# Rounding the second expert matrices by one transfer a chunk instead of two

**Profile.** One profiled execution on the slowest core, in us unless ns is written; L12 is line 12 of the kernel. 1 busy time (PEld: TensorE's weight loads), 2 busy tenths in 40 slices (PEclk: granted clock), 3 DMA queues, 4 the chain that ended last, 5 costly groups with the idle time before them and its releaser, 6 DMA issues.

```text
span 1125.6 us, 20995 instructions; the slowest of 8 cores (1101.5 to 1125.6 us)
## 1 busy us (share of the span) xinstructions
PE 975.4 (87%) x6352; PEld 524.4 (47%) x6471; DVE 503.8 (45%) x1186; ACT 529.3 (47%) x877; POOL 317.1 (28%) x423
## 2 busy tenths in 40 slices
PE   3988979899989999979912799999999999999990
PEld 1455545556555655545501344444444444444440
DVE  3566656567656767676757222020202020202353
ACT  2566656666766677668855312212121312131352
POOL 1123334444543442212100243030312121231144
PEclk9999999999998999999955799999999999999995
DMA  9986977986896676326876989999898989893893
GB/s 247 166 160 149 159 160 152 189 175 154 151 187 163 162 166 152 113 104 200 279 263 241 237 216 195 228 193 227 173 233 160 236 158 248 151 298 98 293 359 148
DMA packets 48602, 217.92 MB, mean 194 GB/s; under 512 B 6141, under 2 KB 6141, under 8 KB 39152
## 3 DMA queue, kind: packets, MB, share of 16 engines
q0 software_dynamic: 23728, 101.43, 50.7%
q1 hardware_dynamic: 24768, 115.15, 29.6%
HBM read 219.50 MB, written 67.11 MB: 255 GB/s over the span
## 4 chain that ended last, share of the span: by engine, by line
PE 68%; DMA 13%; issue 6%; DVE 5%; POOL 3%; ACT 3%; DVEq 0%; SPq 0%; POOLq 0%; ACTq 0%; another core or an unknown queue 0%
PE ps L1426 19%; PE ps L1402 19%; PE ps L518 9%; DMA w<-AR 6%; DMA AR<-w 5%; PE ps L563 4%; PE ps L1028 3%; PE ps L595 2%; PE ps L798 2%; PE ps L788 1%; PE ps L1338 1%; DVE AR L1234 1%; DMA AR<-hsT 1%; PE ps L892 1%; PE ps L939 1%
## 5 line engine op out<-in xcount | busy, mean ns | idle before, releaser
L1402 PE MATMUL ps<-AR 128*128 128x512 bf16 x1000 | 226.8, 382 | 2.8 <-ACT AR L1505 1.7
L1426 PE MATMUL ps<-AR 128*128 128x512 bf16 x969 | 217.6, 379 | 3.0 <-ACT AR L1541 1.8
L518 PE MATMUL ps<-AR 128*128 128x512 bf16 x753 | 180.0, 381 | 1.3 <-issue 0.4
L1541 ACT ACTIVATE AR<-ps 128x512 bf16<-128x512 f32 x128 | 76.1, 597 | 164.6 <-PE ps L1402 154.3
L1426 PEld LDWEIGHTS ps<-AR 128*128 128x128 bf16 x992 | 95.4, 98 | 111.6 <-issue 2.2
L1402 PEld LDWEIGHTS ps<-AR 128*128 128x128 bf16 x1024 | 93.8, 98 | 111.7 <-issue 5.0
L1505 ACT ACTIVATE AR<-ps 128x1024 bf16<-128x1024 bf16 x32 | 32.8, 1024 | 171.4 <-PE ps L1338 171.4
L518 PEld LDWEIGHTS ps<-AR 128*128 128x128 bf16 x768 | 71.8, 98 | 73.0 <-issue 3.1
L1462 DVE TENSOR_SCALAR AR<-ps,gcol 128x512 f32<-128x512 f32 x48 | 33.8, 746 | 147.4 <-PE ps L1426 147.4
L1584 POOL DMA_INDIRECT accd<-AR,idxc x24 | 38.1, 1586 | 155.3 <-DVE AR L1462 104.4
L552 DVE CAST AR<-ps 128x512 bf16<-128x512 f32 x96 | 65.8, 685 | 30.3 <-PE ps L518 30.1
(11 more groups left out here) (184 smaller groups left out, 1512.6 us busy)
## 6 DMA issues: line engine op xcount, KB each, us to landing
AR<-w POOLq DMA_DIRECT2D x56, 512.0 KB, 7.4
w<-AR SPq DMA_DIRECT2D x56, 512.0 KB, 4.3
AR<-w POOLq DMA_DIRECT2D x28, 1024.0 KB, 20.4
AR<-w SPq DMA_DIRECT2D x28, 1024.0 KB
AR<-w SPq DMA_DIRECT2D x8, 2048.0 KB, 15.6
AR<-hs SPq DMA_DIRECT2D x16, 512.0 KB, 5.9
accd<-AR SPq DMA_DIRECT2D x16, 512.0 KB, 3.2
AR<-accd SPq DMA_DIRECT2D x16, 512.0 KB, 9.3
```

The costliest lines, as they stand in the source:

```text
L518: mm = T.matmul(ps[:, 0:512], w[:, kk, 128 * (i % 2):128 * (i % 2 + 1)], g.hs_fm[b][:, 512 * kk:512 * (kk + 1)], start=(kk == 0), stop=(kk ...
L1402: mm = T.matmul(ps[:, 0:512], w1[:, kk, 128 * (m % 4):128 * (m % 4 + 1)], xe[:, KTOP * kk:KTOP * (kk + 1)], start=(kk == 0), stop=(kk == 7))
L1426: mm = T.matmul(pss[nh][:, 0:512], g.h_fm[kk][:, 128 * tm:128 * (tm + 1)], w2[:, kk % 4, 512 * nh:512 * (nh + 1)], start=(kk == 0), stop=( ...
L1541: A.activation(out=g.h_fm[m], in_=g.PS[(24 * e + m) % 6][:, 0:512], func=AF.Silu).then_inc(g.a_f1.sem, g.a_f1.up(e, m))
```

**Old kernel.**

| what | value |
|---|---|
| median time of 3 runs | 1122.25 us (1121.57 to 1123.71) |
| time of the profiled execution | 1127.13 us |
| its span on the slowest core (core 6) | 1125.6 us |
| span of the fastest core (core 1) | 1101.5 us |
| TensorE busy with matmuls | 975.4 us (87%) |
| GpSimd busy | 317.1 us (28%) |
| queue of GpSimd's transfers, share of the 16 DMA engines | 50.7% |
| queue of SyncE's transfers, share of the 16 DMA engines | 29.6% |

**Reference program.**

```python
x = layernorm(x + attention(x, Wq, Wk, Wv, ...))
# inside the mixture of experts:
G, I  = top_k(softmax(x @ choice_w.T) per expert, 512)
h     = silu(einsum('bekd,edf->bekf', x[I], w1))        # w1: 8 x 1024 x 2048
x_mlp = einsum('bekf,efd->bekd', h, w2)                 # w2: 8 x 2048 x 1024
x = layernorm(x + scatter_add(I, G * x_mlp))
```

**Patch.** Each chunk is moved by a single transfer that GpSimd issues, from `w2` in memory to `w216` in memory, rounded on the way. SyncE's stores, the two bounce buffers and the waits for them are gone; the room of the buffers is kept unused. The 56 transfers count on one semaphore, `d_cv`, and the expert stage waits for its last count.

```diff
-    g.d["bnc"] = [ar.alloc(f"bnc{i}", 2048, U) for i in range(2)]
+    ar.alloc("spare", 4096, U)
...
 def sp_out(g, Y):
     Y.wait_ge(g.pe_V.sem, g.pe_V.at(NU - 1, 1))
-    for i in range(2):
-        Y.wait_ge(g.d_bs[i].sem, g.d_bs[i].at(NPC - 2 + i))
...
 def sp_moe(g, Y):
-    for i in range(2):
-        Y.wait_ge(g.d_bs[i].sem, g.d_bs[i].at(NPC - 2 + i))
+    Y.wait_ge(g.d_cv.sem, g.d_cv.at(NPC - 1))
...
 def pool_cast(g, P, x):
-    if x >= 2:
-        P.wait_ge(g.d_bs[x % 2].sem, g.d_bs[x % 2].at(x - 2))
-    P.dma_start(out=g.bnc[x % 2], in_=chunk_of(g.w2, x)).then_inc(g.d_bl[x % 2].sem, g.d_bl[x % 2].up(x))
+    P.dma_start(out=chunk_of(g.w216, x), in_=chunk_of(g.w2, x)).then_inc(g.d_cv.sem, g.d_cv.up(x))
...
 def sp_program(g, Y):
...
-    for x in range(NPC):
-        Y.wait_ge(g.d_bl[x % 2].sem, g.d_bl[x % 2].at(x))
-        Y.dma_start(out=chunk_of(g.w216, x), in_=g.bnc[x % 2]).then_inc(g.d_bs[x % 2].sem, g.d_bs[x % 2].up(x))
     sp_out(g, Y)
```

More of the change, by code:

```diff
@@ L75 @@
 SIGS = [
-    ("d_sm", 16), ("d_h0", 16), ("d_k0", 16), ("d_q0", 16), ("d_v0", 16), ("v_st", 1), ("a_st", 1), ("d_c1", 16), ("d_c2", 16), ("d_ws", 16), ("d_wo", 16), ("d_cw", 16),
+    ("d_sm", 16), ("d_h0", 16), ("d_k0", 16), ("d_q0", 16), ("d_v0", 16), ("v_st", 1), ("a_st", 1), ("d_c1", 16), ("d_c2", 16), ("d_ws", 16), ("d_wo", 16), ("d_cw", 16), ("d_cv", 16),
     ("pe_G", 1), ("a_G", 1), ("v_G", 1), ("pe_GT", 1), ("v_GT", 1), ("v_GO", 1), ("v_halo", 1),
@@ L88 @@
 ]
-SLOTS = [("d_hs", 4), ("d_w", 6), ("d_bl", 2), ("d_bs", 2), ("d_res", 6), ("d_x1b", 4), ("d_x1f", 6), ("d_w1", 6),
+SLOTS = [("d_hs", 4), ("d_w", 6), ("d_res", 6), ("d_x1b", 4), ("d_x1f", 6), ("d_w1", 6),
          ("d_ga", 4), ("d_w2", 6), ("d_e0", 3), ("d_sc", 4), ("d_fl", 8)]
```

**Outcome.** Run time went down by 1.5%.

| | before | after |
|---|---|---|
| median time | 1122.98 us (1121.57 to 1124.82, 4 runs) | 1106.27 us (1105.15 to 1107.25, 4 runs) |
| ratio | | 0.9848, 95% interval 0.9823 to 0.9874 |
| span of the profiled execution, slowest core | 1125.6 us (core 6) | 1105.7 us (core 0) |
| last matmul of the units' value convolutions, core 6 (slowest before) | starts at 466.4 us | starts at 444.6 us |
| the same, core 1 (fastest before) | 451.5 us | 445.6 us |

The kernel is faster by 1.5%, 16.7 us of the median. In some executions of this study one die ran at a lower granted clock; they are left out of every number here.

The account below looks back on a forecast made before the run. TensorE was taken to bound this stretch. From 1122.3 us, 24 us gained by the slowest cores and 4 us given back for shared weight loads made 1102 us, with 1093 to 1120 us in 8 of 10 cases.

Parts of the forecast that it names:

- The main cause: Attention units: GpSimd waits 100.8 us for stores before 56 loads, delaying column factors; core 6 loses 11 us in two windows.
- only the issue remains on GpSimd: GpSimd's program: without the store and its waits, only issuing each transfer remains, 584 ns each, no new work.
- the direct transfer would keep up: Attention units: each transfer near 7.4 us, four per unit 29.6 us if serial, roughly keeping up with some 27 us.
- The forecast slower case: GpSimd's queue: 15 us transfers put 60 us of casts per unit before weights; TensorE waits, about 1150 us; slower 0.16.
- The sum: Whole kernel: slowest cores gain their distance to core 1, less some 4 us: 1122.3 - 24 + 4 = 1102 us.
- The first term: Slowest cores gain about what separates them from core 1, 24 us (core 6 ends at 1125.6, core 1 at 1101.5).
- The second term: GpSimd's queue: some 4 us given back because weight loads share it with casts that now pile up.

**Why the prediction was right.**

**The main cause was as forecast.** The prediction said that GpSimd, standing in its program until a store had emptied a bounce buffer, computed late the small column factors that VectorE multiplies by, and that TensorE lost time through them. Measured: GpSimd's idle time ahead of its 56 issues went from 100.8 us to 0.2 us on the slowest core. On core 6, the slowest before, VectorE's wait for the factors went from 21.0 to 2.5 us, and TensorE's wait at the matmul behind them from 16.1 us to none that is listed. There the attention units ended 21.8 us earlier (last value convolution at 466.4, then 444.6 us). Most of the rest of the 21.8 us is TensorE's busy time from 30 us to that matmul, 404.8 us at a mean granted clock of 0.98 before and 399.6 us at 1.00 after.

Two experiments show that it is this wait and not the stores or the direct form. With load and store kept but four bounce buffers instead of two, the kernel took 1103.7 to 1105.2 us, as fast as the change (1106.3). With the direct transfer kept but GpSimd waiting for the chunk two back, part of the loss returned: the units of the slowest core ended at 454.7 us, 8.4 us later than on that core of the changed kernel. That run took 1109.6 to 1114.3 us; its interval overlaps that of the change, so here the trace decides and not the time.

**That only the issue remains on GpSimd: right.** 584 ns each before, 571 ns after.

**That the direct transfer would keep up: right, its duration too low.** Estimated near the load's 7.4 us, it landed in 11.7 us (median of the slowest core; 9.4 to 11.7 over the cores). Four of 11.7 us are more than a unit of 27 us, but they overlap, and nothing in the units waits for one.

**The forecast slower case did not come.** It had transfers of 15 us that queue ahead of weights which TensorE then waits for. Even with 56 stores of 512 KB added to the changed kernel, where a chunk landed after 38.7 us, the units ended at 445.9 us.

**The sum was mis-sized in both terms, and came close partly by luck.** It forecast 1102 us, a gain of 24 - 4 = 20 us; the time was 1106.3 us, a gain of 16.7. The first term took the slowest core's whole distance to the fastest, 24.1 us of span, as loss from the wait, on the ground that the fastest had little of it. By the traces only 14.9 us of the distance lay in the units (466.4 - 451.5 us at the last value convolution); the other 9.2 us lay behind them (659.2 us from there to the end on core 6, 650.0 us on core 1) and were not the wait's: with the wait gone core 6 still took 658.9 us there. Core 6 did lose 21.8 us up to that mark, near 24, but only because the fastest core had lost 5.9 us there too. The distance was also read from an execution of 1127.1 us, longer than every time in the median from which it was subtracted; in twelve other executions of the kernel before it was 17.3 to 26.0 us, 20.4 in the middle. After the change 6.2 to 8.8 us of distance remain. The second term, 4 us back for weight loads that share GpSimd's queue, has no counterpart: no wait of TensorE for a weight load is listed in the units after. It made up for part of what the first had too much.

**What stays open:** why the part behind the units takes some cores some 6 us longer than others (after, 659.4 us on core 0, now the slowest, and 653.1 us on core 7). Core 1 was 4.2 us slower there after, when all cores enter it within 3 us of each other. The traces place most of it in the expert stage: from its first large matmul to its last, core 1 took 454.5 us before and 458.4 us after, and after, core 0 took 461.6 us and core 7 457.5. That the cores then compete for memory fits, but no run tested it.

GpSimd had to be the one to issue the rounding load: the Trainium skill, "DMA: Bandwidth & Descriptors", section "SWDGE vs HWDGE vs iDMA", ties a cast during a transfer to GpSimd's software path. Every transfer that rounds a chunk in these traces is on GpSimd's queue; no run tried another.

**What to carry to other kernels.**

A wait that an engine makes on behalf of a background transfer delays everything behind it in that engine's program, so look at what comes next there before judging the transfer's own time. A second pair of buffers can be worth as much as a shorter route, when the slots are too few for the slowest stretch (here a median of 1104.7 us with four buffers, 1106.3 us with the direct transfer); count them against landing times beside the heaviest other loads. The total of such a wait is not its price: on core 1 GpSimd waited 85.3 us and the units ended 5.9 us late. And read the gap between the slowest and the fastest core stage by stage before taking it as what a repair can give.

**What the runs showed of the hardware.**

Joining load and store into one transfer saved little of the DMA engines' time, counted as the time that packets took. On core 6 GpSimd's queue rose from 50.7% of 1125.6 us (571 us) to 57.1% of 1103.5 us (630 us), and SyncE's fell from 29.6% (333 us) to 23.8% (263 us): 59 us more against 70 us less for the 56 chunks and all else on these queues.

Nearly full DMA engines did not slow the attention units. With 56 stores of 512 KB added to the changed kernel, their share from 149 to 446 us was 1.05 by the trace's count, TensorE's granted clock stayed at 1.00, and the units ended at 445.9 us (443.4 to 446.3 us over the cores without these stores), while the median landing of a chunk went from 11.7 to 38.7 us.
